# Cross-attention stack: tokens on ScalarE's queue, 48 matmuls of ones in front, a first key block in fp32, a new order of stages

### What does this kernel compute?

```python
# layers 0 and 3 (x stands for hidden_states, ctx for encoder_hidden_states)
q, k, v = x @ Wq, ctx @ Wk, ctx @ Wv                 # 256 -> 1024, 512 -> 1024, split into 16 heads
logits = jnp.einsum('bhqd,bhkd->bhqk', q, k) * scale
col_bias = jnp.zeros((HW, T), logits.dtype)
col_bias = col_bias.at[:, token_indices_A].set((-SUPPRESS * suppress_A_in)[:, None])
col_bias = col_bias.at[:, token_indices_B].set((-SUPPRESS * suppress_B_in)[:, None])
probs = jax.nn.softmax(logits + col_bias[None, None, :, :], axis=-1)
out = jnp.einsum('bhqk,bhkd->bhqd', probs, v)        # heads side by side again
out = out @ Wo + bo + residual
# layers 1 and 2
xn = rmsnorm(x, norm_w)
q, k, v = xn @ wq, cond @ wk, cond @ wv              # 256 -> 256, 512 -> 64, 512 -> 64
attn = jax.nn.softmax(jnp.einsum('btgrd,bsgd->bgrts', qg, k) * scale, axis=-1)
out = residual + jnp.einsum('bgrts,bsgd->btgrd', attn, v).reshape(B, T, -1) @ wo
```

### What does the change do?

The four small loads of the token ids are all issued on ScalarE's queue; before, two of them stood on SyncE's queue after the second part of the first Wq piece. TensorE executes 48 matmuls of `ones` (128x128, f16) into `mix_bank` ahead of `masks.0`. The first block of layer 0's Wk becomes a native piece, so that `keys*.0.0` reads it and the context as they landed, in fp32, and its `round.4` and `prep.4` are gone. The stage lists of all engines are written anew; the diff shows their beginnings.

```diff
-WARM_UP, WARM_ROWS = (0, 128)
+WARM_UP, WARM_ROWS = (48, 128)
...
     "pe": """
-        masks.0 query.0.0 bias.0 query.0.2 query.0.3 query.0.1 keys1.0.0 keys2.0.0 keys3.0.0 keys.0.0 keys1.0.1 keys2.0.1 keys3.0.1
-        keys.0.1 keys1.0.2 keys2.0.2 keys1.0.3 keys3.0.2 score.0.0.0 keys.0.2 vals1.0.0.0 keys2.0.3 shift.0.0.0 keys3.0.3 keys.0.3
-        vals2.0.0.0 expo.0.0.0 vals1.0.1.1 score.0.0.1 vals1.0.1.0 vals3.0.0.0 vals2.0.1.1 vals3.0.1.1 shift.0.0.1 vals.0.0.0
-        vals.0.1.1 expo.0.0.1 vals2.0.1.0 score.0.1.0 vals3.0.1.0 vals1.0.0.1 mix.0.0.0.0 vals2.0.0.1 vals3.0.0.1 shift.0.1.0
-        vals.0.0.1 expo.0.1.0 score.0.1.1 vals.0.1.0 mix.0.0.0.1 small.1 turno.0.0.0 shift.0.1.1 mix.0.0.1.0 small.2 mix.0.0.1.1
...
+        masks.0 bias.0 query.0.0 query.0.1 query.0.2 query.0.3 keys1.0.0 keys2.0.0 keys3.0.0 keys.0.0 keys1.0.1 keys2.0.1
+        keys3.0.1 keys.0.1 keys1.0.2 keys2.0.2 keys3.0.2 score.0.0.0 keys.0.2 keys1.0.3 keys2.0.3 vals1.0.0.0 keys3.0.3 keys.0.3
+        shift.0.0.0 vals1.0.1.0 vals2.0.1.0 expo.0.0.0 score.0.0.1 vals2.0.0.0 vals1.0.0.1 vals2.0.0.1 vals3.0.0.0 vals.0.0.0
+        vals3.0.1.0 shift.0.0.1 vals3.0.0.1 vals.0.0.1 score.0.1.0 expo.0.0.1 vals.0.1.0 mix.0.0.0.0 vals1.0.1.1 vals2.0.1.1
+        shift.0.1.0 mix.0.0.0.1 vals3.0.1.1 vals.0.1.1 expo.0.1.0 score.0.1.1 mix.0.0.1.0 small.1 turno.0.0.0 shift.0.1.1
...
     "act": """
-        query.0.0 query.0.2 round.4 bias.0 query.0.3 query.0.1 round.6 round.7 keys.0.0 keys.0.1 round.10 round.9 keys.0.2 round.11
-        shift.0.0.0 round.12 keys.0.3 expo.0.0.0.0 exphi.0.0.0.0 expo.0.0.0.1 round.15 exphi.0.0.0.1 round.13 round.14 round.16
-        shift.0.0.1 vals.0.0.0 vals.0.1.1 round.17 round.18 expo.0.0.1.0 exphi.0.0.1.0 expo.0.0.1.1 exphi.0.0.1.1 round.19 round.20
-        vals.0.0.1 expo.0.1.0.0 round.21 expo.0.1.0.1 vals.0.1.0 exphi.0.1.0.0 round.22 exphi.0.1.0.1 small.1 round.23 turno.0.0.0
...
+        bias.0 query.0.0 query.0.1 round.3 query.0.2 query.0.3 round.6 keys.0.0 round.7 keys.0.1 round.8 round.9 keys.0.2
+        shift.0.0.0 keys.0.3 expo.0.0.0.0 round.11 round.12 round.15 exphi.0.0.0.0 exphi.0.0.0.1 expo.0.0.0.1 shift.0.0.1
+        vals.0.0.0 round.16 vals.0.0.1 exphi.0.0.1.1 expo.0.0.1.0 expo.0.0.1.1 round.13 exphi.0.0.1.0 shift.0.1.0 vals.0.1.0
+        round.19 vals.0.1.1 expo.0.1.0.0 expo.0.1.0.1 round.21 round.20 exphi.0.1.0.1 small.1 shift.0.1.1 turno.0.0.0 expo.0.1.1.0
...
     "dve": """
-        extras.c extras.0 extras.q extras.3 round.3 query.0.0 query.0.2 prep.4 round.5 prep.5 query.0.3 query.0.1 prep.6 keys.0.0
-        prep.7 round.8 keys.0.1 prep.8 score.0.0.0 keys.0.2 prep.9 prep.11 keys.0.3 score.0.0.1 expo.0.0.0.0 prep.15 expo.0.0.0.1
-        vals.0.0.0 prep.14 score.0.1.0 prep.17 shift.0.1.0 expo.0.0.1.1 mix.0.0.0.0 vals.0.1.1 score.0.1.1 mix.0.0.0.1 vals.0.0.1
-        vals.0.1.0 shift.0.1.1 mix.0.0.1.0 small.1 mix.0.0.1.1 turno.0.0.0 small.2 mix.0.1.0.0 turno.0.0.1 mix.0.1.0.1 proj.0.0
-        mix.0.1.1.0 front.1.0 mix.0.1.1.1 turno.0.1.0 turnx.1.0 turno.0.1.1 query.1.0 score.1.0.0 proj.0.1 shift.1.0.0 front.1.1
...
+        extras.c extras.q extras.0 query.0.0 extras.3 query.0.1 prep.3 query.0.2 round.5 prep.5 query.0.3 prep.6 keys.0.0 prep.7
+        keys.0.1 score.0.0.0 prep.9 round.10 keys.0.2 keys.0.3 prep.10 score.0.0.1 prep.11 prep.12 prep.15 round.14 vals.0.0.0
+        score.0.1.0 expo.0.0.0.1 mix.0.0.0.0 vals.0.0.1 expo.0.0.1.1 prep.13 prep.16 mix.0.0.0.1 vals.0.1.0 vals.0.1.1 mix.0.0.1.0
+        score.0.1.1 prep.14 exphi.0.1.0.0 small.1 mix.0.0.1.1 turno.0.0.0 mix.0.1.0.0 turno.0.0.1 mix.0.1.0.1 small.2 proj.0.0
+        mix.0.1.1.0 front.1.0 mix.0.1.1.1 turno.0.1.0 turnx.1.0 turno.0.1.1 query.1.0 score.1.0.0 proj.0.1 prep.23 front.1.1
...
     "pool": """
-        prep.3 ones.0 ones.1 ones.3 prep.10 prep.12 front.0.1 prep.16 prep.13 prep.18 prep.20 expo.0.0.1.0 prep.21 expo.0.1.0.0
-        prep.23 expo.0.1.0.1 front.0.0 expo.0.1.1.0 expo.0.1.1.1 rms.1.0 prep.28 prep.19 prep.22 rms.1.1 expo.1.0.0.0 expo.1.0.0.1
...
+        ones.3 prep.8 ones.0 front.0.1 expo.0.0.0.0 expo.0.0.1.0 expo.0.1.0.0 front.0.0 expo.0.1.0.1 prep.19 expo.0.1.1.0
+        expo.0.1.1.1 rms.1.0 ones.1 prep.22 prep.21 prep.20 rms.1.1 prep.24 prep.17 expo.1.0.1.1 expo.1.1.0.0 expo.1.1.0.1 prep.18
...
-NATIVE = tuple(piece(*p) for p in (('x', 0, 0), ('q', 0, 0), ('q', 0, 1)))
+NATIVE = tuple(piece(*p) for p in (('x', 0, 0), ('q', 0, 0), ('q', 0, 1), ('k', 0, 0)))
...
                     dst, src = (t.rearrange("p (c n) -> p c n", c=XC) for t in (staged(j), src))
                     sp.dma_start(dst[:, :, 0:2 * P], src[:, :, 0:2 * P]).then_inc(first_units_loaded, 16)
                     sp.dma_start(dst[:, :, 2 * P:], src[:, :, 2 * P:]).then_inc(slot_loaded[slot(j)], 16)
-
-                    sp.wait_ge(pool_ready, TOKENS_CLEARED)
-                    for e in range(2):
-                        rows = slice(HALF * e + 2, HALF * e + 4)
-                        sp.dma_start(tokens[rows, :], token_ids).then_inc(tokens_loaded, 16)
                 else:
                     sp.dma_start(staged(j), src).then_inc(slot_loaded[slot(j)], 16)
                 if j == X_ROWS_AFTER:
@@ -773,9 +767,8 @@
                 return nc.scalar.activation(dst, src, ACT.Copy, scale=scale)
 
             act.wait_ge(pool_ready, TOKENS_CLEARED)
-            for e in range(2):
-                rows = slice(HALF * e, HALF * e + 2)
-                act.dma_start(tokens[rows, :], token_ids).then_inc(tokens_loaded, 16)
+            for first in (0, 2, HALF, HALF + 2):
+                act.dma_start(tokens[first:first + 2, :], token_ids).then_inc(tokens_loaded, 16)
             act.dma_start(mask_rows[:, :], masks).then_inc(masks_loaded, 16)
             for s in ORDER["act"]:
                 name, l = s[0], s[1]
```

More of the change, by code:

```diff
@@ new lines @@
+        shift.0.1.0 mix.0.0.0.1 vals3.0.1.1 vals.0.1.1 expo.0.1.0 score.0.1.1 mix.0.0.1.0 small.1 turno.0.0.0 shift.0.1.1
+        mix.0.0.1.1 expo.0.1.1 small.2 mix.0.1.0.0 turno.0.0.1 proj0.0.0 mix.0.1.0.1 proj1.0.0 proj2.0.0 proj.0.0 mix.0.1.1.0
+        turno.0.1.0 mix.0.1.1.1 turnx.1.0 turno.0.1.1 proj0.0.1 query.1.0 proj1.0.1 proj2.0.1 score.1.0.0 keys1.3.0 proj.0.1
+        keys2.3.0 shift.1.0.0 expo.1.0.0 score.1.0.1 keys3.3.0 turnx.1.1 keys.3.0 shift.1.0.1 expo.1.0.1 query.1.1 vals1.3.1.0
@@ new lines @@
+        keys1.3.2 score.1.1.0 vals2.3.1.0 vals3.3.1.0 vals.3.1.0 shift.1.1.0 mix.1.0.0 expo.1.1.0 score.1.1.1 keys2.3.2 mix.1.0.1
+        keys3.3.2 keys.3.2 shift.1.1.1 turno.1.0.0 expo.1.1.1 mix.1.1.0 proj.1.0 keys1.3.3 keys2.3.3 keys3.3.3 mix.1.1.1 keys.3.3
+        turnx.2.0 turno.1.1.0 proj.1.1 query.2.0 vals1.3.0.0 vals2.3.0.0 score.2.0.1 turnx.2.1 vals3.3.0.0 vals.3.0.0 shift.2.0.1
+        expo.2.0.1 score.2.0.0 query.2.1 vals1.3.1.1 vals1.3.0.1 shift.2.0.0 expo.2.0.0 score.2.1.0 vals2.3.1.1 vals2.3.0.1
@@ new lines @@
+        mix.2.0.1 shift.2.1.0 expo.2.1.0 score.2.1.1 vals3.3.1.1 mix.2.0.0 vals3.3.0.1 vals.3.1.1 vals.3.0.1 shift.2.1.1
+        turno.2.0.0 expo.2.1.1 mix.2.1.0 proj.2.0 keys1.3.1 keys2.3.1 turnx.3.0 keys3.3.1 mix.2.1.1 keys.3.1 query.3.0.0
+        turno.2.1.0 query.3.0.1 score.3.0.0 proj.2.1 shift.3.0.0 turnx.3.1 expo.3.0.0 score.3.0.1 query.3.1.0 shift.3.0.1
+        expo.3.0.1 mix.3.0.0.0 score.3.1.0 query.3.1.1 mix.3.0.0.1 shift.3.1.0 expo.3.1.0 mix.3.0.1.0 score.3.1.1 turno.3.0.0
+        mix.3.0.1.1 shift.3.1.1 expo.3.1.1 mix.3.1.0.0 turno.3.0.2 turno.3.0.3 proj0.3.0 mix.3.1.0.1 proj1.3.0 mix.3.1.1.0
@@ L87 @@
+        turno.3.1.0 proj2.3.0 mix.3.1.1.1 proj.3.0 proj0.3.1 turno.3.1.2 turno.3.1.3 proj1.3.1 proj2.3.1 proj.3.1
     """,
     "act": """
-        query.0.0 query.0.2 round.4 bias.0 query.0.3 query.0.1 round.6 round.7 keys.0.0 keys.0.1 round.10 round.9 keys.0.2 round.11
-        shift.0.0.0 round.12 keys.0.3 expo.0.0.0.0 exphi.0.0.0.0 expo.0.0.0.1 round.15 exphi.0.0.0.1 round.13 round.14 round.16
-        shift.0.0.1 vals.0.0.0 vals.0.1.1 round.17 round.18 expo.0.0.1.0 exphi.0.0.1.0 expo.0.0.1.1 exphi.0.0.1.1 round.19 round.20
@@ L92 @@
-        vals.0.0.1 expo.0.1.0.0 round.21 expo.0.1.0.1 vals.0.1.0 exphi.0.1.0.0 round.22 exphi.0.1.0.1 small.1 round.23 turno.0.0.0
-        small.2 expo.0.1.1.0 turno.0.0.1 exphi.0.1.1.0 expo.0.1.1.1 round.24 exphi.0.1.1.1 front.1.0 round.28 turno.0.1.0 turnx.1.0
-        turno.0.1.1 round.26 query.1.0 front.1.1 expo.1.0.0.0 exphi.1.0.0.0 expo.1.0.0.1 exphi.1.0.0.1 turnx.1.1 shift.1.0.1 keys.3.0
-        expo.1.0.1.0 query.1.1 expo.1.0.1.1 round.25 exphi.1.0.1.0 exphi.1.0.1.1 round.30 expo.1.1.0.0 expo.1.1.0.1 exphi.1.1.0.1
@@ new lines @@
+        shift.0.0.0 keys.0.3 expo.0.0.0.0 round.11 round.12 round.15 exphi.0.0.0.0 exphi.0.0.0.1 expo.0.0.0.1 shift.0.0.1
+        vals.0.0.0 round.16 vals.0.0.1 exphi.0.0.1.1 expo.0.0.1.0 expo.0.0.1.1 round.13 exphi.0.0.1.0 shift.0.1.0 vals.0.1.0
+        round.19 vals.0.1.1 expo.0.1.0.0 expo.0.1.0.1 round.21 round.20 exphi.0.1.0.1 small.1 shift.0.1.1 turno.0.0.0 expo.0.1.1.0
```

(26 more changed lines are left out.)

12 lines of the change are left out of this document (9 added, 3 removed).

### Where does the old version spend its time?

One profiled execution on the slowest core, in us unless ns is written; L12 is line 12 of the kernel. 1 busy time (PEld: TensorE's weight loads), 2 busy tenths in 40 slices (PEclk: granted clock), 3 DMA queues, 4 the chain that ended last, 5 costly groups with the idle time before them and its releaser, 6 DMA issues.

```text
span 137.7 us, 4091 instructions; the slowest of 8 cores (134.2 to 137.7 us)
## 1 busy us (share of the span) xinstructions
PE 123.1 (89%) x1646; PEld 93.7 (68%) x1646; DVE 100.5 (73%) x211; ACT 84.7 (62%) x165; POOL 72.9 (53%) x71
## 2 busy tenths in 40 slices
...
DMA packets 5622, 16.25 MB, mean 118 GB/s; under 512 B 738, under 2 KB 1508, under 8 KB 5604
## 3 DMA queue, kind: packets, MB, share of 16 engines
q1 hardware_dynamic: 5592, 16.00, 38.0%
...
HBM read 15.73 MB, written 0.26 MB: 116 GB/s over the span
## 4 chain that ended last, share of the span: by engine, by line
PE 81%; DVE 7%; DMA 4%; issue 3%; ACT 2%; POOL 2%; SPq 0%; DVEq 0%; POOLq 0%; ACTq 0%
PE ring L496 39%; PE ring L761 9%; PE expo_bank L695 9%; PE ring L502 6%; PE mix_bank L742 4%; DMA tokens<-token_ids 4%; PE ring L751 3%; PE expo_bank L704 2%; PE mix_bank L731 2%; DVE shift_in_True L1008 2%; PE max_banks L675 2%; PE max_banks L659 2%; PE max_banks L668 1%; PE max_banks L662 1%; PE ring L596 1%
## 5 line engine op out<-in xcount | busy, mean ns | idle before, releaser
L1143 POOL TENSOR_TENSOR expo_lo<-expo,expo_hi 128x512 f16<-128x512 f32 x22 | 25.3, 1159 | 13.7 <-ACT expo_hi L866 13.1
L858 ACT ACTIVATE expo<-expo_bank 128x512 f32<-128x512 f32 x32 | 18.8, 602 | 9.0 <-PE expo_bank L704 9.0
L866 ACT ACTIVATE expo_hi<-expo_bank 128x512 f16<-128x512 f32 x30 | 18.0, 611 | 0.0
L496 PE MATMUL ring<-ctx_t_hi,w_k_hi 128*128 128x256 f16 x64 | 17.5, 273 | 0.0
L496 PE MATMUL ring<-ctx_t_lo,w_k_hi 128*128 128x256 f16 x64 | 17.4, 273 | 0.0
L496 PE MATMUL ring<-ctx_t_hi,w_k_lo 128*128 128x256 f16 x64 | 17.4, 272 | 0.0
L1104 POOL TENSOR_TENSOR w_v_lo<-staging,w_v_hi 128x1024 bf16<-128x1024 f32 x5 | 11.3, 2262 | 9.5 <-ACT w_v_hi L773 9.5
L773 ACT ACTIVATE queries_hi<-ring 128x512 f16<-128x512 f32 x8 | 4.8, 601 | 16.1 <-PE ring L502 14.3
L502 PE MATMUL ring<-staging 128*128 128x256 f32 x32 | 11.9, 554 | 2.0 <-DMA staging<-weights 2.0
L1008 DVE TENSOR_REDUCE shift_in_True<-max_banks 128x8 f32<-128x1024 f32 x8 | 9.8, 1223 | 3.4 <-PE max_banks L662 3.2
L496 PE MATMUL ring<-w_v_hi,ctx_t_hi 128*128 128x512 f16 x32 | 12.2, 381 | 0.0
...
## 6 DMA issues: line engine op xcount, KB each, us to landing
...
tokens<-token_ids ACTq DMA_DIRECT2D x2, 0.1 KB
```

The costliest lines, as they stand in the source:

```text
L496: mm = nc.tensor.matmul(dst, lhs(a, c), rhs(b, c), start=c == 0 and a + b == 0, stop=c == chunks - 1 and a == 1)
L858: nc.scalar.activation(expo[:, n % P_LANES, :], expo_bank[n % 2][:, :], ACT.Exp).then_inc(exped, 1)
L866: nc.scalar.activation(expo16[0][:, n % P16_LANES, :], expo_bank[n % 2][:, :], ACT.Exp).then_inc(exp_hi["act"], 1)
L1143: nc.gpsimd.tensor_tensor(lo, expo[:, n % P_LANES, :], hi, ALU.subtract).then_inc(split_pool, 1)
```

### What were the times without the change?

| | before |
|---|---|
| median of 3 runs | 140.01 us (139.97 to 141.68) |
| span of the profiled execution, slowest core | 137.7 us (cores 134.2 to 137.7) |
| TensorE matmul busy | 123.1 us (89%), 1646 instructions |
| VectorE busy | 100.5 us (73%) |
| ScalarE busy | 84.7 us (62%) |
| GpSimd busy | 72.9 us (53%) |
| chain of waits, by engine | TensorE 81%, VectorE 7%, DMA 4% |
| DMA of the weights (SyncE's queue) | 16.00 MB |

### What was predicted before the run?

TensorE, 89% of the span, was taken to bound the kernel. A second key block 4.9 us earlier, less about 0.9 us for lowered clock and later waits, gave 140.0 - 4.0 = 136.0 us, range 134.2 to 138.3.

### Faster or slower?

The kernel now needs 2.0% more time.

| | before | after |
|---|---|---|
| median, runs taken in turn on one chip | 141.15 us (139.97 to 141.68, 5 runs) | 144.25 us (143.30 to 145.73, 5 runs) |
| ratio of the times | | 1.020, 95% interval 1.014 to 1.026 |
| span of the profiled execution, slowest core | 137.7 us | 142.3 us (its own time 144.08 us) |
| mean granted clock of the eight cores | 0.985 to 1.000 | 0.947 to 0.972 |
| VectorE busy / GpSimd busy | 100.5 / 72.9 us | 107.1 / 60.9 us |

The kernel became 2.0% slower. Later runs stand on other chips, so each is compared with runs of the kernel before on its own chip; on two of them some executions had cores at a granted clock of 0.81 to their end, which makes an execution of the kernel before 15 to 17 us longer and is said where it occurs.

What follows compares the result with a forecast made beforehand.

Steps and rivals of the forecast that it cites:

- the lead of the front: Up to the second key block: it starts near 18.2 us instead of 23.1, 4.9 us less.
- the rest of the chain is TensorE's own work and moves along: Behind the second key block: TensorE's later work keeps the 4.9 us won, less about 0.9 us given back.
- gap and later waits: Before the second key block and later: a lowered clock and waits, other engines being well filled, give back about 0.9 us.
- 1.00 for granted: fp32 matmuls in front: granted clock read as 1.00 in both stretches, at 0.42 and at 0.22 us per matmul.
- The bias: Front of TensorE: no longer held up by VectorE's token work, it ends near 7 us.
- The first key block: Front of TensorE, after the queries: eight fp32 matmuls taking 1.8 us.
- The second key block: End of the front: starts near 18.2 us instead of 23.1.
- VectorE's split as what ends last: Before the second key block: VectorE's token work ends near 13 us, then splits, rounding and query remainders add 5.2 us.
- a row forecast to end at 15.8: TensorE's fp32 row from near 7 us: 32 query matmuls 7.0 us, first key block 1.8; past it at 16 us.
- what was expected of them: Start of TensorE: ones bring it to the fast level while it would stand idle, fp32 matmuls at 0.22 us.

### Why was the prediction wrong?

The prediction was 136.0 us, a gain of 4 us; measured was a loss of 3.1 us (144.25 beside 141.15, ratio 1.020, 1.014 to 1.026).

**The step that failed** is the one that carried the lead of the front to the end, "the rest of the chain is TensorE's own work and moves along". The main cause of the loss is the new order behind the front. At full clock everything behind the first score of layer 0 takes 109.2 to 109.3 us in the kernel before (seven of eight cores) and 113.0 to 113.3 us with the new order (the five cores that had no lowered clock there, in three runs on three chips). Ones, an fp32 key block and an earlier bias, put into the kernel before with its own order, left it at 109.2 to 109.4 us on the cores at full clock. The slowest core of the first comparison took 115.6 us for this part: about 4.1 us more by the order and 2.3 by lowered clocks, and the 1.8 us won in front are less than the order alone costs. With the first key block split again and the fp32 matmuls of the front broken up by a wait, so that two of the front's changes were undone, the kernel was still 3.1 us slower than before (144.36, 143.77 to 146.64, beside 141.22, 140.10 to 143.05). On a core that was granted full clock from end to end in that run, layer 0 took 37.1 us in place of 35.8, and layers 1 and 2 took 37.7 in place of 34.7. In those two layers TensorE's idle time is 3.9 us in place of 1.5, which is 2.4 of the 3.0 us; the other 0.6 are matmuls, about 20 of which stand in this stretch and no longer in the last, which is 0.4 us shorter.

Why it idles can be read from the stage lists and the trace, in part. The new lists give VectorE three more low parts of weights and GpSimd four fewer; over the kernel VectorE is busy 107.1 us in place of 100.5 and GpSimd 60.9 in place of 72.9. GpSimd has nothing to do for most of the time from 10 to 40 us, and its weight splits of 2.1 us now stand behind the inv_rms of layers 1 and 2. There one of them blocks the scaling by that inv_rms on VectorE, which takes 2.21 us in place of 0.35 on every core, and TensorE waits 1.9 us for it. With GpSimd held back at that place the instruction took 0.35 us again, but the same block came back at the next layer and no time was won (145.44 us beside 144.36 without the hold). How the rest of the order's 4.1 us divides among the moved stages was not taken apart.

**The clock.** That a gap lowers it was foreseen, at 0.9 us for gap and later waits together. It came in two places. In front TensorE stood idle for 1.3 us until the masks landed and 0.7 us until the bias, and on the slowest core it was then granted 0.50 from 8 to 11 us, which is about 1.7 us of the fp32 work. Later, behind the wait for x_norm, five of the eight cores were granted about half for 3 to 7 us, among them the slowest, and three kept 1.00. The five take 39.2 to 40.5 us for layers 1 and 2, the three 37.7, so the slowest core loses 1.6 us and the others up to 2.8 on top of the 3.0 that the order costs there at full clock. That the blocked x_norm brings this drop is borne out by the hold on GpSimd: with it the clock stayed at 1.00 behind that x_norm on all eight cores, and it fell on all eight 17 us later, behind the x_norm that was blocked then. Such a drop also comes without a blocked x_norm: one core of the kernel before had a clock of 0.95 in these layers and took 36.3 us.

**The fall to 0.81 was not foreseen.** The prediction took 1.00 for granted, as the slowest core before had it. In the profiled execution after, every core had 0.81 for 14 to 16 us, from 14 to 18 us on; at most 15.2 x 0.19 = 2.9 us, part of it in the front. It goes with earlier and denser fp32 work in front, though which property of it counts was not isolated. On two other chips, where the kernel after itself did not run, all four variants of it with the new order had cores at 0.81 for nearly the whole of every execution (medians 155.6 to 157.5 us beside 138.3 to 138.7), the kernel before in 2 of 22, the kernel before with the fp32 key block in 5 of 6, with ones and the bias ahead of its queries in 3 of 6, and with the ones alone in 1 of 10. So the ones alone are not the cause. On the chip where the kernel before ran at 0.96 to 0.99 itself, the fall does not divide the two kernels, and the 3.1 us are there all the same; that is why it is not named as the main cause of the first result. The Trainium skill names, in "TensorE: Matmul & The Clock Gate", section "Seeing it yourself", a limit on peak current that takes a whole die to 13/16 of TensorE's clock once three of its cores run dense matmuls, and adds that operands of all ones don't trip it. The level (0.81) agrees, and so do the ones (1 of 10 executions with them, 2 of 22 without); here pairs of cores fell, not only whole dies.

**Terms of the front.** The bias was put at 7 us. It ended at 8.0 on the slowest core, since the masks, loaded behind four token loads, landed at 6.8 us instead of 4.2. Over the eight cores TensorE took them up at 3.9 to 5.3 us before and, with four loads ahead of them and no ones, at 4.8 to 7.8. The first key block was counted as 8 fp32 records at 0.22 us; it is 16 (48 with the queries), so 3.5 us and not 1.8, which is more than the 2.6 us of the three 16-bit terms it replaced. The second key block was forecast for 18.2 us, with VectorE's split as what ends last. It began at 20.8 on the slowest core, and there the split was ready at 19.4 and TensorE's own fp32 row ended last: bias 1.0 us late, eight records more (at 0.21 us each at full clock) 1.4 us and the lowered clock 2.5 us, on top of a row forecast to end at 15.8. The lead over before was 2.3 us, not 4.9. And 23.1 us was the slowest core's value: the other cores before were ahead of it, with their first score at 25.0 to 27.3 us in place of 28.5, so the front had less to give than one core showed. What the token loads alone cost or give was not measured.

The ones did what was expected of them, eight fp32 records in 1.99 us in place of 3.75, but put into the kernel before they gained nothing: 138.12 us beside 138.31 (ratio 0.998, 0.994 to 1.002). The time went into waiting for the bias, 2.3 us. With the bias moved ahead as well it was 0.6% less (ratio 0.994).
